# A decoder layer stack in fp32: biases moved to TensorE, table sets loaded on demand, quantised values turned as rounded fp32

## The chip, the core and the metric

The kernel runs on one core of a Trainium2 chip. The metric is the device time of one execution in microseconds (us), given as the median of several runs. One further execution was recorded by the hardware profiler, and all rows below come from it. The engines are TensorE (PE, with its weight loads as PEld), VectorE (DVE), ScalarE (ACT), GpSimd (POOL) and SyncE (SP), which only issues DMAs. Each engine runs its own instructions in order and waits on semaphores.

## What is computed

Two decoder layers with a normalisation after each sub-layer, over x of 32 x 128 tokens x 128 features (all fp32). `_layernorm` has no weights. Cut to its six steps:

```python
x = _layernorm(x + mamba(x))                      # conv over 4 taps, silu, scan over 16 states, gated
x = _layernorm(x + window_attention(x, ctx))      # 16 heads of 8, window of 16 keys, biases bq, bk, bv, bo
x = _layernorm(x + moe(x))                        # 8 experts, top 2, and a shared one, silu
x = _layernorm(x + causal_self_attention(x))      # one head of 128
x = _layernorm(x + merge(softmax(mask(x @ ctx.T / sqrt(128))) @ ctx) + b_merge)
h = gelu(bitlinear(x, w1, b1)); x = _layernorm(x + bitlinear(h, w2, b2))
# bitlinear: rmsnorm, rows rounded to 8 bit, weights to -1, 0, 1, then a product and a bias
```

In the code, the fifth step and the two bitlinears together are the "cross" layer.

## The kernel before

The 32 sequences are worked in 8 groups of 4 (`G`, `NB`), so most tiles are 128 partitions x 512 elements, and those of the scan 128 x 1024 (two halves of 256 channels). A group passes through seven layers, each a generator on each engine: `front` (convolution, step sizes), `scan`, `gates`, `keys`, `window` (windowed attention and the choice of experts), `experts` (experts and the self-attention), `cross`. They form a pipeline over groups: while group g+3 is in its scan, g+2 is in the window layer, g+1 in the experts and g in the cross layer. `run` writes the rounds out: a first front layer alone, rounds that fill the pipeline, a loop over the full rounds, and three rounds that empty it (window, experts and cross; experts and cross; cross alone). In each round an engine takes the pieces of its layers (a piece ends at a `yield`) in the order of the lists in `SLOTS`, written out beforehand. A piece whose layer has no part in a round is left out; the order of the rest stays. So an engine that waits in one piece holds up the pieces behind it.

The scan (`scan_layer`) does, for each of 16 states n: ACT makes `decay` (an Exp over 128 x 1016); DVE multiplies `drive` = du x B, where B comes from PSUM (`b_ps`), runs `tensor_tensor_scan` into the one tile `state`, and multiplies `read` = state x C, where C comes from PSUM (`c_ps`); POOL adds `read` to `y_sum`. DVE's order is scan n, read n, drive n+1. POOL's first add of a group takes `through` = xi x D, which ACT made in the front layer.

The window layer makes values per batch on PE (`xv_ps`); DVE adds the bias row `v_bias` to both halves and writes `v_blk` (L1210, L1211). POOL masks the keys per head (`k_heads`).

The cross layer: DVE masks and shifts the scores, ACT takes Exp, DVE multiplies by 1/sum (L1127), PE turns the weights and multiplies with the context, ACT copies that (`atted`, L991), PE adds x4 and the merge product in PSUM (L758, L759), DVE adds the merge bias (L1350) and normalises. Then come the square on ACT (L1014), its sum on DVE (L1362), and the quantisation: a multiplication with the row's scale and an addition of `MAGIC` = 1.5 x 2^23, which rounds; a second instruction subtracts `MAGIC`, clips at 127 and writes bf16 (`xq`, L1370; `h_q`, L1387). PE turns the bf16 tiles (L767, L791) and ACT copies them out of PSUM (L1020, L1038).

ACT's functions live in table sets. After every Silu (L828, L863, L947) and after the Gelus (L1026) the code asks for the set of Exp and Ln (`preload_act_table_set`, L829, L864, L949, L1027); ahead of each Silu the compiler puts a load of its own.

## Time and profile before

| what | us |
|---|---|
| median of 3 runs (lowest to highest) | 1355.26 (1354.05 to 1356.35) |
| the profiled execution | 1357.67 |
| its span, first to last instruction | 1355.9 |
| DVE busy in the span | 1133.6 |
| PE busy in the span | 908.7 |
| ACT busy in the span | 850.5 |
| POOL busy in the span | 396.6 |

Busy time is time in which an engine worked on an instruction, waits on semaphores left out, but a wait inside an instruction counts as busy. Matmuls are pipelined, so PE's busy time is not time at its peak.

### The profile page before, as it was taken

To read this page: it belongs to the slowest core of one execution; us is meant where nothing else is said; L and a number is where in the kernel's file an instruction comes from. 1 tells how busy PE (TensorE), PEld (TensorE's weight loads), DVE (VectorE), ACT (ScalarE), POOL (GpSimd) and SP (SyncE) were. 2 spreads that over 40 slices of the span, in tenths; PEclk is the share of its full clock that TensorE was granted. 3 is DMA by queue.
4 is the path that set the end of the run, shared out by engine and by line. 5 is a ranking of instruction groups with operands and counts; after the bars stand their busy time and mean duration, and the time that the engine had idled before them with its cause. 6 is when DMAs were issued, how large, how long until landed. Compare 5 with 4: busy or idle time off the path is not lost. (4 is left out here: it accounts for less than half of the span.)

```text
span 1355.9 us, 15636 instructions
## 1 busy us (share of the span) xinstructions
PE 908.7 (67%) x5590; PEld 439.4 (32%) x5590; DVE 1133.6 (84%) x1606; ACT 850.5 (63%) x1146; POOL 396.6 (29%) x206
## 2 busy tenths in 40 slices
PE   0535278548867885788658874886588658857652
PEld 0212033213333433343334333342343233433241
DVE  2399989998989999999989998999989995663535
ACT  0353353457847877788668866786687556766823
POOL 3033434334433532243324332333233322100000
PEclk9957577678977987689779986898679768986855
DMA  5000000000000000000000000000000000000000
GB/s 141 8 8 1 1 7 9 0 8 9 1 0 8 11 1 0 24 11 1 1 24 10 0 0 11 13 10 0 0 16 11 1 0 9 11 1 18 0 8 8
DMA packets 29360, 13.64 MB, mean 10 GB/s; under 512 B 7512, under 2 KB 28912, under 8 KB 29296
## 3 DMA queue, kind: packets, MB, share of 16 engines
q1 hardware_dynamic: 21904, 10.55, 2.9%
q10 hardware_dynamic: 7392, 2.29, 0.7%
q8 instruction: 33, 0.54, 0.2%
q14 instruction: 31, 0.25, 0.1%
HBM read 10.74 MB, written 2.10 MB: 9 GB/s over the span
## 5 line engine op out<-in xcount | busy, mean ns | idle before, releaser
L425 POOL TENSOR_TENSOR y_sum<-y_sum,read 128x1024 f32<-128x1024 f32 x120 | 291.5, 2429 | 499.8 <-DVE read L1176 498.8
L1167 DVE TENSOR_TENSOR_SCAN state<-decay,drive 128x1024 f32<-128x1024 f32 x128 | 325.4, 2542 | 2.5
L875 ACT ACTIVATE decay<-delta,a_neg 128x1016 f32<-128x1016 f32 x128 | 144.5, 1135 | 60.4 <-DVE state L1167 40.8
L1176 DVE TENSOR_TENSOR read<-state,c_ps 128x1024 f32<-128x1024 f32 x128 | 156.1, 1220 | 9.9 <-issue 0.2
L1156 DVE TENSOR_TENSOR drive<-du,b_ps 128x1024 f32<-128x1024 f32 x128 | 155.1, 1211 | 3.9 <-PE b_ps L534 3.8
L439 POOL TENSOR_TENSOR k_heads<-kT,head_mask 128x1280 f32<-128x1280 f32 x32 | 76.0, 2375 | 198.7 <-PE win_ps L594 146.1
L537 PE MATMUL c_ps<-bc_split,sel 96*128 96x512 bf16 x128 | 58.7, 459 | 96.2 <-DVE read L1176 96.2
L534 PE MATMUL b_ps<-bc_split,sel 96*128 96x512 bf16 x128 | 56.1, 438 | 73.3 <-DVE drive L1156 41.7
L680 PE MATMUL two_ps<-x,w_up 128*128 128x512 f32 x128 | 81.0, 718 | 23.7 <-DVE ak L1286 23.6
L947 ACT ACT_TABLE_LOAD x72 | 92.4, 1283 | 1.8 <-issue 0.4
L949 ACT ACT_TABLE_LOAD x72 | 92.4, 1283 | 1.3
L914 ACT ACTIVATE probs<-probs 128x512 f32<-128x512 f32 x64 | 39.5, 624 | 52.9 <-DVE probs L1220 52.9
L594 PE MATMUL win_ps<-k_heads,qT 64*32 64x512 f32 x512 | 70.1, 618 | 0.0
L1286 DVE TENSOR_TENSOR ak<-aq,two_ps 128x512 f32<-128x512 f32 x64 | 43.6, 681 | 29.4 <-PE two_ps L685 29.3
L494 PE MATMUL last_ps<-xT,w_conv 128*128 128x512 f32 x128 | 62.8, 636 | 0.7 <-ACT xT L821 0.7
L682 PE MATMUL two_ps<-ak,w_down 128*128 128x512 f32 x112 | 63.2, 649 | 0.0
L947 ACT ACTIVATE aq<-two_ps,up_col 128x512 f32<-128x512 f32 x64 | 44.0, 687 | 26.2 <-PE two_ps L680 25.6
L537 PEld LDWEIGHTS c_ps<-bc_split,sel 96*128 96x128 bf16 x128 | 13.3, 104 | 138.1 <-DVE read L1176 126.9
L534 PEld LDWEIGHTS b_ps<-bc_split,sel 96*128 96x128 bf16 x128 | 13.2, 103 | 122.1 <-DVE drive L1156 69.3
L603 PE MATMUL win_ps<-ident,probs 128*128 128x128 f32 x256 | 41.3, 295 | 15.7 <-ACT probs L914 15.7
L1218 DVE TENSOR_REDUCE top<-win_ps 128x8 f32<-128x512 f32 x64 | 43.9, 686 | 6.1 <-PE win_ps L594 5.9
L1220 DVE TENSOR_TENSOR probs<-win_ps,top 128x512 f32<-128x512 f32 x64 | 44.3, 692 | 2.2
(311 smaller groups left out, 1955.1 us busy)
## 6 DMA issues: line engine op xcount, KB each, us to landing
x_in<-in_x SPq DMA_DIRECT2D x8, 256.0 KB, 2.9
ctx_win<-in_ctx SPq DMA_DIRECT2D x8, 256.0 KB, 3.0
out_x<-out_tok SPq DMA_DIRECT2D x8, 256.0 KB, 2.3
ctx_tok<-in_ctx ACTq DMA_DIRECT2D x7, 256.0 KB, 2.9
last_tiles<-in_L_attn_conv_w SPq DMA_DIRECT2D x1, 512.0 KB
w_up<-in_L_ffn_up_w SPq DMA_DIRECT2D x1, 512.0 KB
w_down<-in_L_ffn_down_w SPq DMA_DIRECT2D x1, 512.0 KB
last_tiles<-in_L_ffn_w SPq DMA_DIRECT2D x2, 256.0 KB
```

Of the source, the lines that this page charges most:

```text
L425: pool.tensor_tensor(y_sum[:], y_sum[:], read[:, n % 2], ALU.add).then_inc(sem("y_sum"), 1)
L439: pool.tensor_tensor(k_heads[:], kT[:, b].unsqueeze(1).broadcast_to([P, PAIRS, PAD + L]), head_mask[:].unsqueeze(2).broadcast_to([P, PAIRS ...
L534: pe.matmul(b_ps[:], sel[:, n], bc_split[:], start=True, stop=True).then_inc(sem("b_ps"), 1)
L537: pe.matmul(c_ps[:], sel[:, NS + n], bc_split[:], start=True, stop=True).then_inc(sem("c_ps"), 1)
L594: mm = pe.matmul(win_ps[u][QB * c:QB * c + QB, :], qT[rows_u, b * L + QB * c:b * L + QB * c + QB], k_heads[rows_u, :, QB * c:QB * c + KW], ...
L680: pe.matmul(two_ps[1][:], w_up[:, i - 1], x2[:], start=True, stop=True).then_inc(sem("up_ps"), 1)
L875: act.activation(decay[:, n % 2, :, 1:], delta[:].rearrange("p h (b t) -> p (h b) t", b=NB)[:, :, 1:], ACT.Exp, scale=a_neg[:, n:n + 1]).t ...
L947: act.activation(hid[:], two_ps[1][:], ACT.Silu, bias=up_col[:, i - 1:i] if i else shu_col[:]).then_inc(sem("hid"), 1)
L949: act.preload_act_table_set("natural_log_exp_and_others")
L1156: dve.tensor_tensor(drive[:], du[:], b_ps[:].unsqueeze(1).broadcast_to(both), ALU.mult).then_inc(sem("drive"), 1)
L1167: dve.tensor_tensor_scan(state[:].rearrange("p h t -> p (h t)"), decay[:, n % 2].rearrange("p s t -> p (s t)"), drive[:].rearrange("p h t ...
L1176: dve.tensor_tensor(read[:, n % 2], state[:], c_ps[:].unsqueeze(1).broadcast_to(both), ALU.mult).then_inc(sem("read"), 1)
```

## The change

- *Biases.* The value bias and the merge bias are each split into three bf16 rows on DVE once at the start (`bias_split`), and PE adds them into PSUM with a matmul of ones (`rows_1`; `rows_pad` leaves out the padding of the first block). DVE's value adds become ACT copies of PSUM into `v_blk`; DVE's merge add goes, and the x4 part of the merge is issued ahead of the wait for `atted`.
- *Softmax of the cross layer.* The weights stay unscaled; 1/sum is applied by ACT as it copies `atted`, in four pieces.
- *Sum of squares.* After the normalisation it follows from variance and deviation: two 128x4 products instead of a square on ACT and a sum on DVE.
- *Quantised values.* The subtraction of `MAGIC` and the bf16 tile go: PE turns the rounded fp32 values, and ACT subtracts `MAGIC` as it copies them out of PSUM into bf16.
- *Scan.* `state` has two buffers and DVE's order becomes scan n, drive n+1, read n. `through` goes: ACT writes xi x D into `y_sum` itself, in the scan layer, and POOL adds all 16 reads to it.
- *Table sets.* A helper `table` asks for a set only where the last one asked for was another; the loads after each Silu go.
- *Order.* All lists of `SLOTS` are new, as pieces came and went. The front layer's convolution now waits for `x5`, as the merge result stays in PSUM until it is normalised.

```diff
     "pool": {
-        "window": (0, 2, 5, 9),
-        "scan": (1, 3, 4, 6, 7, 8, 10, 11, 12, 13, 14, 15, 16, 17, 18, 19),
+        "scan": (0, 2, 4, 5, 6, 8, 9, 11, 12, 13, 14, 15, 16, 17, 18, 19),
+        "window": (1, 3, 7, 10),
...
-        "window": (0, 9, 12, 13, 14, 18, 19, 23, 25, 33, 37, 38, 40, 47, 48, 52, 58, 68, 73, 80, 83, 91, 92, 100, 101, 102),
-        "scan": (1, 2, 3, 4, 5, 6, 7, 11, 15, 16, 21, 22, 26, 27, 28, 31, 32, 36, 39, 42, 44, 45, 49, 50, 53, 54, 55, 56,
-            60, 61, 64, 65, 66, 69, 70, 71, 72, 78, 79, 82, 85, 86, 90, 95, 97, 99, 103, 104, 106),
-        "cross": (8, 10, 20, 30, 35, 43, 51, 59, 74, 75, 81, 84, 88, 94, 96, 105, 108),
-        "experts": (17, 24, 29, 34, 41, 46, 57, 62, 67, 76, 89, 93, 98, 107),
-        "front": (63, 77, 87),
+        "window": (0, 9, 18, 19, 25, 30, 32, 33, 39, 42, 43, 44, 49, 50, 55, 56, 68, 74, 77, 79, 81, 82, 86, 88, 90),
+        "scan": (1, 2, 4, 5, 8, 10, 11, 12, 13, 14, 15, 20, 22, 23, 26, 29, 31, 35, 36, 37, 38, 40, 41, 45, 47, 48, 51,
+            52, 53, 58, 63, 64, 70, 72, 76, 78, 84, 89, 91, 92, 93, 94, 95, 96, 97, 98, 99, 100, 104),
+        "cross": (3, 6, 16, 21, 27, 28, 60, 66, 67, 69, 71, 75, 83, 101, 103),
+        "experts": (7, 17, 24, 34, 46, 57, 62, 65, 73, 80, 85, 87, 102, 105),
+        "front": (54, 59, 61),
...
+        "cross": (0, 2, 9, 18, 21, 24, 30, 39, 60, 64, 65, 67, 68, 74, 76, 77, 79, 81, 84, 86, 89, 91, 98),
+        "experts": (1, 6, 17, 28, 31, 43, 52, 57, 61, 69, 72, 78, 80, 82, 87, 97, 99, 100),
+        "keys": (3, 13),
+        "scan": (4, 7, 10, 11, 20, 22, 33, 34, 44, 50, 51, 63, 83, 88, 95, 96, 101),
+        "window": (5, 8, 16, 19, 25, 26, 27, 29, 32, 35, 36, 37, 38, 40, 45, 46, 47, 48, 53, 55, 56, 59, 62, 66, 70, 71,
+            75, 85, 90, 94),
+        "gates": (12, 14, 15),
+        "front": (23, 41, 42, 49, 54, 58, 73, 92, 93),
...
-                        pool.tensor_tensor(y_sum[:], y_sum[:], read[:, n % 2], ALU.add).then_inc(sem("y_sum"), 1)
                     else:
-                        pool.wait_ge(sem("through"), g + 1)
-                        if not first:
-                            pool.wait_ge(sem("wout_ps"), g)
-                        pool.tensor_tensor(y_sum[:], through[:], read[:, 0], ALU.add).then_inc(sem("y_sum"), 1)
+                        pool.wait_ge(sem("y_start"), g + 1)
+                    pool.tensor_tensor(y_sum[:], y_sum[:], read[:, n % 2], ALU.add).then_inc(sem("y_sum"), 1)
...
                 def values(b):
+                    if first and b == 0:
+                        pe.wait_ge(sem("bias_split"), 5)
                     for c in range(BLOCKS):
+                        if c == 0:
+                            pe.matmul(win_ps[1][:, 0:D], rows_pad[:].rearrange("p u k -> p (u k)"), bias_split[:, 0],
+                                      start=True, stop=False, skip_group_check=True)
+                        if c == 1:
+                            pe.matmul(win_ps[1][:, D:], rows_1[:], bias_split[:, 0:1].broadcast_to([SPLIT, BLOCKS - 1, D]),
+                                      start=True, stop=False, skip_group_check=True)
                         for p in (0, KW):
                             mm = pe.matmul(win_ps[1][p:p + KW, c * D:(c + 1) * D], ctxT[:, b, QB * c:QB * c + KW],
-                                           wt["xv"][:], start=True, stop=True)
+                                           wt["xv"][:], start=False, stop=True, skip_group_check=True)
...
+                pe.matmul(last_ps[0][:], rows_1[:], bias_split[:, 1:2].broadcast_to([SPLIT, NB, D]), start=True, stop=False,
+                          skip_group_check=True)
+                for b in range(NB):
+                    pe.matmul(last_ps[0][:, b * D:(b + 1) * D], x4[:, b * L:(b + 1) * L], ident[:], start=False, stop=False,
+                              skip_group_check=True)
                 pe.wait_ge(sem("atted"), g + 1)
                 for b in range(NB):
-                    pe.matmul(last_ps[0][:, b * D:(b + 1) * D], x4[:, b * L:(b + 1) * L], ident[:], start=True, stop=False)
-                    mm = pe.matmul(last_ps[0][:, b * D:(b + 1) * D], atted[:, b], wt["wm"][:], start=False, stop=True)
+                    mm = pe.matmul(last_ps[0][:, b * D:(b + 1) * D], atted[:, b], wt["wm"][:], start=False, stop=True,
+                                   skip_group_check=True)
                 mm.then_inc(sem("merge_ps"), 1)
                 yield
 
-                pe.wait_ge(sem("xq"), g + 1)
+                pe.wait_ge(sem("ri"), g + 1)
                 if beside_front:
                     pe.wait_ge(sem("dt_used"), (g + 4) * HALVES + 1)
                 for b in range(NB):
-                    mm = pe.transpose(last_psb[1][:, b * L:(b + 1) * L], xq[:, b], ident_b[:])
+                    mm = pe.transpose(last_ps[1][:, b * L:(b + 1) * L], ri[:, b], ident[:])
                 mm.then_inc(sem("xqT_ps"), 1)
...
-                    pe.wait_ge(sem("h_q"), g * NB + b + 1)
+                    pe.wait_ge(sem("h_ri"), g * NB + b + 1)
                     for k in range(HK):
-                        mm = pe.transpose(last_psb[1][:, k * P:(k + 1) * P], h_q[:, b, k * P:(k + 1) * P], ident_b[:])
+                        mm = pe.transpose(last_ps[1][:, k * P:(k + 1) * P], h_act[:, b, k * P:(k + 1) * P], ident[:])
...
+            loaded = []
+
+            def table(name):
+
+                if loaded != [name]:
+                    act.preload_act_table_set(name)
+                    loaded[:] = [name]
...
+                    table(SILU)
                     act.wait_ge(sem("up_ps"), g * (EXPERTS + 1) + i + 1)
                     act.activation(hid[:], two_ps[1][:], ACT.Silu, bias=up_col[:, i - 1:i] if i else shu_col[:]
                                    ).then_inc(sem("hid"), 1)
-                    act.preload_act_table_set("natural_log_exp_and_others")
...
             def scan_layer(g, first=False, last=False):
+                if not first:
+                    act.wait_ge(sem("wout_ps"), g)
+                for h in range(HALVES):
+                    mm = act.activation(y_sum[:, h], xi[:, h], ACT.Copy, scale=d_col[:, h:h + 1])
+                mm.then_inc(sem("y_start"), 1)
                 for n in range(NS):
-                    if n:
-                        yield
+                    yield
                     if n < NS - 1:
...
+                    yield
+                    act.wait_ge(sem("xv_ps"), g * NB + b + 1)
+                    if b:
+                        act.wait_ge(sem("xo_ps"), g * NB + b)
+                    v = win_ps[1][:].rearrange("p (c i u d) -> p c i u d", c=BLOCKS, i=PAIRS, u=2)
+                    act.activation(v_blk[0:KW, :, :, 0:HD], v[0:KW, :, :, 0], ACT.Copy)
+                    act.activation(v_blk[KW:P, :, :, VC:VC + HD], v[KW:P, :, :, 1], ACT.Copy).then_inc(sem("v_blk"), 1)
...
-                act.activation(atted, last_ps[1][:].rearrange("p (b d) -> p b d", b=NB), ACT.Copy).then_inc(sem("atted"), 1)
+                act.wait_ge(sem("cross_inv"), g + 1)
+                for b in range(NB):
+                    mm = act.activation(atted[:, b], last_ps[1][:, b * D:(b + 1) * D], ACT.Copy, scale=cross_sum[:, b:b + 1])
+                mm.then_inc(sem("atted"), 1)
...
-                    act.activation(hqT[:, b % 2], last_psb[1][:, 0:HID].rearrange("p (k t) -> p k t", k=HK), ACT.Copy
-                                   ).then_inc(sem("hqT"), 1)
+                    act.activation(hqT[:, b % 2], last_ps[1][:].rearrange("p (k t) -> p k t", k=HK), ACT.Identity,
+                                   bias=magic_off[:]).then_inc(sem("hqT"), 1)
...
-                    if n or not first:
-                        dve.wait_ge(sem("read"), g * NS + n)
-                    dve.tensor_tensor_scan(state[:].rearrange("p h t -> p (h t)"),
+                    if n >= 2 or not first:
+                        dve.wait_ge(sem("read"), g * NS + n - 1)
+                    dve.tensor_tensor_scan(state[:, n % 2].rearrange("p h t -> p (h t)"),
                                            decay[:, n % 2].rearrange("p s t -> p (s t)"),
                                            drive[:].rearrange("p h t -> p (h t)"), 0.0, ALU.mult, ALU.add
                                            ).then_inc(sem("state"), 1)
+                    if n < NS - 1:
+                        yield
+                        dve.wait_ge(sem("state"), g * NS + n + 1)
+                        make_drive(g, n + 1)
                     yield
                     dve.wait_ge(sem("c_ps"), g * NS + n + 1)
                     dve.wait_ge(sem("state"), g * NS + n + 1)
                     if n >= 2:
                         dve.wait_ge(sem("y_sum"), g * NS + n - 1)
-                    dve.tensor_tensor(read[:, n % 2], state[:], c_ps[:].unsqueeze(1).broadcast_to(both), ALU.mult
+                    dve.tensor_tensor(read[:, n % 2], state[:, n % 2], c_ps[:].unsqueeze(1).broadcast_to(both), ALU.mult
                                       ).then_inc(sem("read"), 1)
-                    if n < NS - 1:
-                        yield
-                        make_drive(g, n + 1)
...
-                    dve.wait_ge(sem("xv_ps"), g * NB + b + 1)
-                    v = win_ps[1][:].rearrange("p (c i u d) -> p c i u d", c=BLOCKS, i=PAIRS, u=2)
-                    vb = v_bias[:].rearrange("p c (i u d) -> p c i u d", i=PAIRS, u=2)
-                    dve.tensor_tensor(v_blk[0:KW, :, :, 0:HD], v[0:KW, :, :, 0], vb[0:KW, :, :, 0], ALU.add)
-                    dve.tensor_tensor(v_blk[KW:P, :, :, VC:VC + HD], v[KW:P, :, :, 1], vb[KW:P, :, :, 1], ALU.add
-                                      ).then_inc(sem("v_blk"), 1)
                     for u in range(2):
...
-                weigh("cross", cross_w, cross_sum, g)
+                shift("cross", cross_w, cross_w, cross_top, g * 2)
+                yield
+                dve.wait_ge(sem("cross_exp"), g + 1)
+                dve.tensor_reduce(cross_sum[:], cross_w, X, ALU.add).then_inc(sem("cross_step"), 1)
+                dve.wait_ge(sem("cross_step"), g * 2 + 2)
+                dve.reciprocal(cross_sum[:], cross_sum[:]).then_inc(sem("cross_inv"), 1)
                 yield
                 dve.wait_ge(sem("merge_ps"), g + 1)
-                dve.tensor_tensor(merged, by_batch(last_ps[0][:]), bm_row[:].unsqueeze(1).broadcast_to([P, NB, D]), ALU.add
-                                  ).then_inc(sem("merged"), 1)
-                dve.wait_ge(sem("merged"), g + 1)
-                token_stats(1)
-                yield
-                token_norm(1, x5, "x5")
+                token_stats(1, by_batch(last_ps[0][:]))
+                yield
+                dve.wait_ge(sem("token_rs"), g * 2 + 1)
+                dve.tensor_tensor(ss[:], mv[:, :, 1], rs[:], ALU.mult).then_inc(sem("quant_step"), 1)
+                dve.wait_ge(sem("quant_step"), g * 11 + 1)
+                dve.tensor_tensor(ss[:], ss[:], rs[:], ALU.mult).then_inc(sem("ss1"), 1)
+                token_norm(1, x5, by_batch(last_ps[0][:]), "x5")
...
-                dve.wait_ge(sem("sq5"), g + 1)
-                dve.tensor_reduce(ss[:], sq5, X, ALU.add).then_inc(sem("ss1"), 1)
-                yield
-                dve.wait_ge(sem("quant_step"), g * 10 + 1)
+                dve.wait_ge(sem("quant_step"), g * 11 + 2)
                 quant_scale(1)
                 for b in range(NB):
                     mm = dve.tensor_scalar(ri[:, b], x5[:, b], qs[:, b:b + 1], MAGIC, ALU.mult, ALU.add)
                 mm.then_inc(sem("ri"), 1)
-                dve.wait_ge(sem("ri"), g + 1)
-                dve.tensor_scalar(xq[:], ri, MAGIC, 127.0, ALU.subtract, ALU.min).then_inc(sem("xq"), 1)
...
-                for b in range(NB):
-                    dve.wait_ge(sem("h_ri"), g * NB + b + 1)
-                    dve.tensor_scalar(h_q[:, b], h_act[:, b], MAGIC, 127.0, ALU.subtract, ALU.min).then_inc(sem("h_q"), 1)
...
+            dve.memset(rows_1[:], 0.0)
+            dve.memset(rows_pad[:], 0.0)
+            dve.tensor_copy(bias_split[:], bias_f).then_inc(sem("bias_split"), 1)
+            dve.wait_ge(sem("bias_split"), 1)
+            for i in range(3):
+                dve.memset(rows_1[32 * i:32 * i + 1], 1.0)
+                dve.memset(rows_pad[32 * i:32 * i + 1, :, PAD:], 1.0)
+            dve.tensor_tensor(bias_rest, bias_f, bias_split[:], ALU.subtract).then_inc(sem("bias_split"), 1)
+            dve.wait_ge(sem("bias_split"), 2)
+            dve.tensor_copy(bias_split[32:64], bias_rest[32:64])
+            dve.tensor_copy(bias_split[64:96], bias_rest[64:96]).then_inc(sem("bias_split"), 1)
...
```

## Rows read from the trace of the kernel before

**Rows 1.** The page, busy time and share of the span of each engine.
```profile
PE 908.7 (67%) x5590; PEld 439.4 (32%) x5590; DVE 1133.6 (84%) x1606; ACT 850.5 (63%) x1146; POOL 396.6 (29%) x206
```
**Rows 2.** Stretches: length, then busy PE, PEld, DVE, ACT, POOL; granted clock, DMA, GB/s.
```profile
67.60:165.00 97.40, 38.24 (x70) 12.38 (x70) 93.93 (x54) 39.45 (x42) 35.59 (x15) 0.62 0.01 3
165.00:414.60 249.60, 173.68 (x1146) 77.08 (x1146) 229.33 (x236) 144.58 (x180) 98.00 (x40) 0.78 0.02 5
414.60:1126.80 712.20, 530.87 (x3454) 262.58 (x3454) 677.71 (x974) 515.18 (x695) 242.58 (x101) 0.83 0.03 7
1126.80:1355.90 229.10, 146.01 (x866) 77.58 (x866) 115.01 (x297) 137.88 (x207) 9.29 (x4) 0.74 0.03 8
```
**Rows 3.** Groups on DVE: count, busy us, mean ns, idle time before them.
```profile
L1176 DVE TENSOR_TENSOR read<-state,c_ps 128x1024 f32<-128x1024 f32 x128 | 156.1, 1220 | 9.9 <-issue 0.2
...
L1211 DVE TENSOR_TENSOR v_blk<-win_ps,v_bias 64x256 f32<-64x256 f32 x32 | 13.7, 428 | 0.4
...
L1387 DVE TENSOR_SCALAR last_tiles<-last_tiles 128x512 bf16<-128x512 f32 x32 | 11.3, 417 | 0.0
...
L1127 DVE TENSOR_TENSOR last_tiles<-last_tiles,cross_sum 128x512 f32<-128x512 f32 x8 | 5.7, 713 | 0.3
...
L1328 DVE TENSOR_TENSOR peak<-peak,rr 128x4 f32<-128x4 f32 x16 | 2.5, 156 | 3.8 <-ACT rr L1007 3.8
```
**Rows 4.** The scans alone (L1167) in two stretches: length, busy DVE, clock, DMA.
```profile
67.60:165.00 97.40, 50.91 (x16) 0.62 0.01 3
165.00:414.60 249.60, 82.11 (x32) 0.78 0.02 5
```
**Rows 5.** In order of time, DVE and POOL: start us, length us, instruction.
```profile
72.54 2.29 DVE L1167 TENSOR_TENSOR_SCAN state<-decay,drive 128x1024 f32<-128x1024 f32 x1
74.93 1.22 DVE L1176 TENSOR_TENSOR read<-state,c_ps 128x1024 f32<-128x1024 f32 x1
76.07 1.22 DVE L1156 TENSOR_TENSOR drive<-du,b_ps 128x1024 f32<-128x1024 f32 x1
77.32 3.42 DVE L1167 TENSOR_TENSOR_SCAN state<-decay,drive 128x1024 f32<-128x1024 f32 x1
...
165.33 1.22 DVE L1147 TENSOR_TENSOR delta<-sp_abs,sp_relu 128x1024 f32<-128x1024 f32 x1
166.58 3.26 DVE L1149 TENSOR_TENSOR du<-delta,xi 128x1024 f32<-128x1024 f32 x1
...
76.24 2.35 POOL L430 TENSOR_TENSOR y_sum<-through,read 128x1024 f32<-128x1024 f32 x1 [61.60 <-DVE read L1176]
...
165.29 3.47 POOL L425 TENSOR_TENSOR y_sum<-y_sum,read 128x1024 f32<-128x1024 f32 x1 [3.54 <-DVE read L1176]
```
**Rows 6.** Groups on PE: columns as in rows 3.
```profile
L603 PE MATMUL win_ps<-ident,probs 128*128 128x128 f32 x256 | 41.3, 295 | 15.7 <-ACT probs L914 15.7
...
L685 PE MATMUL two_ps<-comb_split,sel 96*128 96x512 bf16 x64 | 25.3, 395 | 11.4 <-ACT aq L947 11.1
...
L791 PE MATMUL last_ps<-ident_b,last_tiles 128*128 128x128 bf16 x128 | 18.4, 291 | 15.0 <-DVE last_tiles L1387 15.0
...
L758 PE MATMUL last_ps<-ident,x 128*128 128x128 f32 x64 | 13.5, 296 | 0.7 <-ACT last_tiles L991 0.7
```
**Rows 7.** Groups on ACT: columns as in rows 3.
```profile
L947 ACT ACT_TABLE_LOAD x72 | 92.4, 1283 | 1.8 <-issue 0.4
...
L991 ACT ACTIVATE last_tiles<-last_ps 128x512 f32<-128x512 f32 x8 | 4.7, 583 | 4.3 <-PE last_ps L753 4.3
```
**Rows 8.** In order of time after the last scan, ACT and PE.
```profile
1254.54 1.28 ACT L947 ACT_TABLE_LOAD   x1
...
1258.48 1.28 ACT L947 ACT_TABLE_LOAD   x1
...
1311.68 1.12 PE L748 MATMUL last_ps<-ident,last_tiles 128*128 128x128 f32 x4 [5.22 <-DVE last_tiles L1127]
```
**Rows 9.** In order of time ahead of the first scan, DVE.
```profile
61.10 0.69 DVE L1133 TENSOR_TENSOR resid_scan<-last_ps,bc_next 96x512 f32<-96x512 f32 x1 [14.08 <-ACT bc_next L832]
```

139 lines of the change are left out of this document (69 added, 70 removed).

## The prediction

> **What bounds the kernel now.** I read the views in this order. The busy times of the whole span come first [rows 1]: VectorE (DVE) is busy for 84% of it. Such a mean mixes stages, so the next view cuts the span where a group's scan starts [rows 2]. Until 1126.8 us DVE is busy nearly throughout: 93.93 of 97.40 us in the first scan, 229.33 of 249.60 in the next two, and 677.71 of 712.20 in the five rounds that also hold the cross layer. So a round is 142.4 us long and DVE idles for 6.9 of them, while TensorE (PE) is busy for 106.2 and ScalarE (ACT) for 103.0. From 1126.8 on no scan is left, DVE is busy half the time, and the end comes from chains that pass from engine to engine. Third, the groups of DVE instructions by line [rows 3] price what the change takes away. Fourth, DVE and GpSimd (POOL) in order of time [rows 5] show something that busy time hides: a scan that takes 2.28 us by itself (below) is recorded at 3.42 when a POOL add is under way as it begins. The add of 76.24 ends at 78.59 and the scan of 77.32 at 80.74, 2.15 us later. The scan stood still for 1.14 us.
>
> So before 1126.8 us a microsecond of DVE work is worth nearly a microsecond of time, and after it a microsecond on the chain is.
>
> **The change part by part: the five full rounds.** Per group DVE loses the two value adds of each batch, 2 x 13.7/8 = 3.43 us by the row of one of them; three fp32 passes over 128x512 of 0.69 us on average (the product with 1/sum, whose row stands in [rows 3], the merge bias, the sum of squares), 2.07 us; and five bf16 conversions, four of h_q at 11.3/8 = 1.41 and one of xq like one of them, 0.42. That is 7.33 us. Two tiny products for the sum of squares come in, at the 0.16 of the 128x4 product in [rows 3], so 7.0 net. Each scan step now runs scan, next drive, read, with two state buffers. The read no longer waits for the scan just before it, a gap of 9.9/128 = 0.077 us, but the drive does, as `drive` has one buffer: the gap moves and I count nothing for it. So 7.0 us a round, 35 in five.
>
> What takes this work over has to stay hidden. ACT gets eight value copies a group. The nearest rows are a 128x512 copy out of PSUM at 0.58 us [rows 7] and the DVE form of the same piece at 0.42 [rows 3]; I take 0.4, 3.2 us. The attention copy in four pieces adds an estimated 0.5, the square that goes saves about 0.6. Against this, table loads fall. Today each Silu and Gelu stands between two loads, 26 a round at 1.283 us [rows 7]. Counting changes of set along the new ACT order gives 15 that are asked for, and 5 more if the scan's Exp, which asks for nothing, needs a load after a Silu: 15 to 20. So ACT falls by 5 to 11 us, to 98 at most of some 135. While DVE's 128.5 us cover it, ACT costs nothing; with that cover gone, the 3.2 us a round.
>
> PE gets more. A fp32 transpose costs 41.3/128 = 0.32 us and a bf16 one 18.4/128 = 0.14 [rows 6]; 20 a group change over, 3.6 us. The value bias is 512 bf16 columns a batch in two matmuls and the merge bias 512 more: by the 0.395 us of that form [rows 6] 5 x 0.4 = 2 us, 3 if splitting costs. So PE rises by about 6 us, to 112 of 135, which is 83%: under DVE, but its waits now reach DVE sooner. I charge nothing in the sum and keep 4 us a round for the range.
>
> **The scan's collision with POOL.** In the old order the drive stands between read and scan, so POOL's add, released by the read, is halfway through when the scan starts. In the new order the scan follows the read directly in the first stage, and in 11 of 16 steps elsewhere. Which of the two starts first then decides. The read of 74.93 ends at 76.15 and the add starts at 76.24; a DVE instruction that waits for nothing starts before its predecessor's end, as the drive of 76.07 does. At 165 us there is a direct case [rows 5]: DVE's delta, two SBUF inputs, is not slowed (1.22 us), the POOL add of 165.29 takes 3.47 instead of 2.35, and DVE's du waits in its turn (3.26). So I expect DVE to win, POOL to wait out the scan, and its add to run beside drive and read; the drive of 76.07 ran beside an add in 1.22 us, so it isn't slowed. Drive plus read is 2.4 us, the add 2.35, so little is left over; I take 0.1 us a step.
>
> First stage: the scans take 50.91 us [rows 4]; at 2.28 each (the 2.29 of the very first one, before any add, in [rows 5] bears this out) 16 make 36.5. So 14.4 come back, less 1.5: 12.9 us. Next two stages: 82.11 against 73.0, 9.1 too long; where a filler stands between read and scan POOL still comes first, so I take half, 4.6, plus 6.9 of value adds: 11.5. In the five rounds I change nothing here.
>
> The Trainium skill states this too: by "SBUF — State Buffer", section "Who interferes with whom", a DVE instruction with two SBUF inputs and a GpSimd one that reads SBUF exclude each other, and the first to issue holds the port. The rows at 165 us agree (3.47 against 2.35).
>
> **The last 229 us.** The final cross layer is one chain. Its transposes no longer wait for sum, reciprocal and product (0.7 + 0.2 + 0.7 = 1.6); the x4 half of the merge goes ahead of its wait (13.5/8 = 1.7, [rows 6]); off the chain also go the merge bias (0.7), squares and sum less the products (0.9), the xq conversion (0.5), and, ahead of the first h transposes, three roundings and a conversion at about 0.4 (1.6). Against that: the attention copy +0.5, and five sets of four fp32 transposes at 1.12 us [rows 8], some 0.5 more each than four bf16 ones, +2.5. Net -4. In the stage before, the last experts share the engines with another cross layer and step every 3.94 us (loads at 1254.54 and 1258.48, [rows 8]), of which two loads and a Silu make 3.3. Without the pair, PE, Silu, spread and product set an estimated 3.15; five such steps and the first three give 4 to 5, the cross chain's savings 4: -9. The stage with the last window layer: -5. Together -18. Bounds: 0, if the new order of pieces puts other waits in, and -32, if all 16 loads that go there (of 42, 20 us) and 12 us of chain come off.
>
> The bias rows are split on DVE before the first scan, about ten small instructions; DVE is idle for 14.08 us there [rows 9], which covers them. Uncovered they cost 2 us.
>
> **Sum.** 35 + 12.9 + 11.5 + 18 = 77.4 us off a span of 1355.9: 1278.5. The profiled execution took 1357.67, 1.8 more than its span, and the median of the runs shown lies 2.4 below it: 1277.9.
>
> **The rivals.** *Another engine takes DVE's place.* PE is in order and at 83%, and ACT begins a round with seven pieces ahead of the second decay, among them the start of y_sum, which waits for the output projection of the group before. If DVE waits 4 us more in each of seven stages and the tail gives nothing, 28 + 18 are lost: 1324. For it speaks PE's share; against it that ACT gets lighter and that DVE's idle time is 6.9 us a round in all.
>
> *POOL starts first (slower).* If the add starts ahead of a directly following scan, each such pair costs the add's 2.35 us. In the first stage that is 1.2 a step more than the 1.14 of now, so +18 instead of -13: 31 lost. In the seven other stages 77 pairs x 2.35 = 181. That gives 1278 + 212 = 1490. From 77/2.35 = 33 of the 92 pairs on, the kernel is slower. Against it: the rows at 165 us, and the 0.09 us between the read's end and the add.
>
> *More comes back than busy time.* Some of DVE's idle time is waits for the value matmuls, which ACT now takes. If 3 us go in each of five rounds and the tail gives its 32: 1278 - 15 - 14 = 1249.
>
> *No change.* The DVE work taken out would have to come back as waits one for one; nothing in the rows does that.
>
> **Chances.** Forecast 0.62, another engine in the way 0.22, more comes back 0.09, POOL first 0.05, no change 0.02. The range for 8 in 10 reaches nearly to the second case and past the third, whose idle time could go further (3 us more in each of five rounds, 1234): 1236 to 1320. Faster by over 0.2% (2.7 us, about what a measurement of this kernel can tell from no change) 0.92, within it 0.02, slower 0.06: POOL's case, and one in a hundred for a new order of pieces that costs all the gain.
>
> **What would show it.** Right: rounds near 135 us with DVE busy for 128.5; scans of the first stage near 2.3 us, with the POOL adds beside them recorded at about 4.6; that stage at 84.5 us; 20 or 15 table loads a round; a tail near 211. Wrong: scans at 4.5 us (POOL first); DVE idle for over 10 us a round with PE or ACT as releaser; rounds above 140; a tail above 225. It would also fail if the value copies on ACT came late and held up the scores behind them in the window layer: PE's wait for v_blk ahead of the second score shows that.

## The result, and the profile after

The changed kernel takes 1278.59 us (median of four runs, 1277.45 to 1280.89) against 1354.65 for the kernel before beside it (1348.48 to 1356.35): a ratio of 0.9448, interval 0.9415 to 0.9481. The profiled execution took 1277.91 us, its span is 1276.4. The forecast was 1278. That the number is met so closely is luck: of the four terms of the sum two were too small and two too large, by 3.5 to 5.4 us each, and these errors cancel.

First the busy times of the span, the row that answers to [rows 1]:

```profile
PE 888.7 (70%) x5648; PEld 425.1 (33%) x5662; DVE 1065.7 (83%) x1505; ACT 809.9 (63%) x1174; POOL 553.4 (43%) x207
```

Then the span cut where [rows 2] cut it, at DVE's copy `bc_split` ahead of a group's scan and at the last product with the gates: the first scan, the next two, the five rounds, the rest. Columns are the stretch and its length, the busy times of PE, PEld, DVE, ACT and POOL with their instruction counts, and the granted clock.

```profile
66.50:145.70 79.20, 35.61 (x70) 11.54 (x70) 77.57 (x54) 36.52 (x39) 63.21 (x15) 0.65 0.01 4
145.70:389.20 243.50, 167.23 (x1160) 74.41 (x1160) 217.37 (x220) 140.16 (x186) 137.64 (x42) 0.79 0.02 5
389.20:1069.90 680.70, 525.23 (x3494) 255.50 (x3505) 649.37 (x904) 498.75 (x722) 332.06 (x101) 0.85 0.03 8
1069.90:1276.40 206.50, 140.72 (x871) 73.92 (x873) 101.88 (x271) 121.14 (x205) 9.29 (x4) 0.83 0.03 8
```

The first stage gave 97.40 - 79.20 = 18.2 us, the next two 6.1, the five rounds 31.5, the tail 22.6, and the setup ahead of them 1.1: 79.5 together. In the middle stages DVE lost 12.0 us of work, but its idle time rose from 20.3 to 26.1 us. In the rounds it lost 28.3 and idles 31.3 in place of 34.5.

Next the groups of DVE instructions by line (count, busy us, mean ns, then idle time just before them and what ended it), answering to [rows 3], with two that grew:

```profile
L1219 DVE TENSOR_TENSOR_SCAN state<-decay,drive 128x1024 f32<-128x1024 f32 x128 | 309.0, 2414 | 2.0 <-issue 1.0 <-ACT decay L895 0.3
L1208 DVE TENSOR_TENSOR drive<-du,b_ps 128x1024 f32<-128x1024 f32 x128 | 155.6, 1215 | 10.5 <-PE b_ps L533 7.9
L1232 DVE TENSOR_TENSOR read<-state,c_ps 128x1024 f32<-128x1024 f32 x128 | 155.3, 1213 | 0.7
...
L1169 DVE TENSOR_TENSOR last_tiles<-last_tiles,cross_top 128x512 f32<-128x512 f32 x8 | 14.1, 1758 | 0.3
...
L1197 DVE COPY bc_split<-bc_next 96x512 bf16<-96x512 bf16 x8 | 5.5, 693 | 5.9 <-ACT bc_next L869 5.9
```

The read's gap of 9.9 us is gone (0.7); the drive's idle time rose from 3.9 to 10.5, most of it a wait for PE. The scans alone, in the first three stretches ([rows 4] has the first two of before; the third was 192.38 then):

```profile
67.60:145.70 78.10, 36.55 (x16) 0.65 0.01 4
145.70:389.20 243.50, 79.51 (x32) 0.79 0.02 5
389.20:1069.90 680.70, 192.93 (x80) 0.85 0.03 8
```

And DVE and POOL in order of time in the first stage, the place of [rows 5] (start, duration):

```profile
76.07 2.28 DVE L1219 TENSOR_TENSOR_SCAN state<-decay,drive 128x1024 f32<-128x1024 f32 x1
78.39 1.22 DVE L1208 TENSOR_TENSOR drive<-du,b_ps 128x1024 f32<-128x1024 f32 x1
79.53 1.21 DVE L1232 TENSOR_TENSOR read<-state,c_ps 128x1024 f32<-128x1024 f32 x1
80.66 2.28 DVE L1219 TENSOR_TENSOR_SCAN state<-decay,drive 128x1024 f32<-128x1024 f32 x1
```

```profile
76.24 4.27 POOL L429 TENSOR_TENSOR y_sum<-y_sum,read 128x1024 f32<-128x1024 f32 x1 [61.58 <-DVE read L1232]
80.82 4.28 POOL L429 TENSOR_TENSOR y_sum<-y_sum,read 128x1024 f32<-128x1024 f32 x1 [0.31 <-DVE read L1232]
```

The scan starts 0.17 us before the add; it takes 2.28 us, and the add is recorded at 4.27, which is what is left of the scan and then some 2.2 of its own. A step is 80.66 - 76.07 = 4.59 us. Most of the rise in POOL's busy time, from 396.6 to 553.4 us, is such waiting, as the number of its instructions rose by one. In the whole kernel nine of the 128 scans take more than 2.5 us (3.2 to 4.4), and each of these starts while an add is already under way.

The table loads of ACT, by line: those asked for, and those in front of the scan's Exp that nothing asks for.

```profile
L816 ACT ACT_TABLE_LOAD x122 | 156.5, 1283 | 2.9 <-PEq L1460 0.8
...
L895 ACT ACT_TABLE_LOAD x34 | 43.6, 1283 | 0.6
```

In a full round that is 15 and 5, so 20 where there were 26.

One round does not fit. By the starts of delta, the rounds with a front layer take 132.8 to 135.4 us (140.1 to 144.8 before), but the last, which has none, 142.3 up to the product with the gates (141.7 before). Its windows of 8 us, columns as above, and the longest of DVE's waits in it (total, times, longest):

```profile
975.00:983.00 8.00, 3.70 (x67) 2.48 (x70) 7.90 (x9) 5.06 (x8) 6.86 (x3) 0.50 0.00 0
983.00:991.00 8.00, 8.00 (x54) 3.31 (x46) 5.98 (x7) 2.58 (x4) 5.97 (x2) 0.50 0.01 2
991.00:999.00 8.00, 6.32 (x48) 2.53 (x50) 5.58 (x6) 7.00 (x9) 3.58 (x2) 0.71 0.00 0
```

```profile
DVE top L1266 <- PE win_ps L601: 5.1, 3, 3.5
```

PE is busy for 3.70 of 8 us, the granted clock stands at 0.50 (the lower level, 1.2 GHz), and the scores that come next run at it while DVE idles. A second part of this round's length lies behind its last scan: from that scan's end to the product with the gates 5.4 us pass before the change and 9.2 after it. Most of the difference is one wait of DVE (3.1 us, the longest of the two counted here):

```profile
DVE x L1160 <- ACT squares_two L835: 3.5, 2, 3.1
```

### The profile page after: what moved, and what is told of

Its sections match the earlier page's. It is cut to its first block and busy times, and to the rows that moved or that the text cites. A ratio compares the mean times of both kernels' runs of the same rounds, so it can differ in the third digit from the quotient of the medians.

```text
span 1276.4 us, 15811 instructions
## 1 busy us (share of the span) xinstructions
PE 888.7 (70%) x5648; PEld 425.1 (33%) x5662; DVE 1065.7 (83%) x1505; ACT 809.9 (63%) x1174; POOL 553.4 (43%) x207
## 5 line engine op out<-in xcount | busy, mean ns | idle before, releaser
L429 POOL TENSOR_TENSOR y_sum<-y_sum,read 128x1024 f32<-128x1024 f32 x128 | 466.8, 3647 | 438.5 <-DVE read L1232 437.4
L1219 DVE TENSOR_TENSOR_SCAN state<-decay,drive 128x1024 f32<-128x1024 f32 x128 | 309.0, 2414 | 2.0 <-issue 1.0
L1208 DVE TENSOR_TENSOR drive<-du,b_ps 128x1024 f32<-128x1024 f32 x128 | 155.6, 1215 | 10.5 <-PE b_ps L533 7.9
L687 PE MATMUL two_ps<-x,w_up 128*128 128x512 f32 x128 | 75.0, 669 | 15.9 <-DVE ak L1334 15.9
L533 PE MATMUL b_ps<-bc_split,sel 96*128 96x512 bf16 x128 | 58.9, 460 | 16.7 <-DVE bc_split L1197 13.1
L689 PE MATMUL two_ps<-ak,w_down 128*128 128x512 f32 x112 | 60.2, 621 | 0.0
L951 ACT ACTIVATE pT<-win_ps 128x512 f32<-128x512 f32 x64 | 37.6, 596 | 28.5 <-PE win_ps L610 27.9
L610 PEld LDWEIGHTS win_ps<-ident,probs 128*128 128x128 f32 x256 | 31.6, 151 | 41.3 <-ACT probs L947 34.3
```

What stands on the lines that cost most here:

```text
L429: pool.tensor_tensor(y_sum[:], y_sum[:], read[:, n % 2], ALU.add).then_inc(sem("y_sum"), 1)
L610: mm = pe.transpose(win_ps[u][:, i * P:(i + 1) * P], probs[:, 2 * pair:2 * pair + 2].rearrange("p h k -> p (h k)"), ident[:])
L687: pe.matmul(two_ps[1][:], w_up[:, i - 1], x2[:], start=True, stop=True).then_inc(sem("up_ps"), 1)
L689: pe.matmul(two_ps[0][:], w_down[:, i - 2], hid_w[:], start=False, stop=False)
L1208: dve.tensor_tensor(drive[:], du[:], b_ps[:].unsqueeze(1).broadcast_to(both), ALU.mult).then_inc(sem("drive"), 1)
L1219: dve.tensor_tensor_scan(state[:, n % 2].rearrange("p h t -> p (h t)"), decay[:, n % 2].rearrange("p s t -> p (s t)"), drive[:].rearrange( ...
```

## The experiments

All are edits of the changed kernel but two, which edit the kernel before. The edits are shown cut, some lines of them in words. Times are medians; stretches come from the profiled execution and are cut as above.

**The order put back.**

```
 scan n; yield
-drive n+1; yield
-read n (waits c_ps, state, y_sum)
+read n (waits c_ps, state, y_sum); yield
+drive n+1
```

> The changed kernel, with the read of each scan step put ahead of the next drive again (scan, read, drive, as before the change); the two state buffers and everything else stay. Theory (the new order gains by the port that DVE and POOL share): the POOL add is halfway when the next scan starts, so the 16 scans of the first stage go from 36.6 back to about 51 us and that stage from 79 to 94 to 97; the next two stages gain or lose 2 to 3, the five rounds about nothing: 1293 to 1300 us in all. Rival (the port is beside the point, the stage became shorter by work that left DVE): first stage within 2 us of 79, and the whole within 3 us of the changed kernel.

1412.24 us, 134 more than the changed kernel and 4.2% above the kernel before (ratio 1.0421, 1.0382 to 1.0461). The first stage went from 79.2 to 99.2 us, its 16 scans from 36.6 to 52.35, a little more than the port theory gave (94 to 97 and 51); but the middle took 20 us more and the five rounds 90, where it had said "2 to 3" and "about nothing". The rounds' row, DVE's scans and POOL's adds:

```profile
429.10:1199.50 770.40, 561.52 (x3494) 268.67 (x3505) 716.84 (x905) 500.47 (x722) 236.91 (x101) 0.80 0.03 7
```

```profile
L1219 DVE TENSOR_TENSOR_SCAN state<-decay,drive 128x1024 f32<-128x1024 f32 x128 | 377.1, 2946 | 7.9 <-ACT decay L895 4.0
...
L429 POOL TENSOR_TENSOR y_sum<-y_sum,read 128x1024 f32<-128x1024 f32 x128 | 304.4, 2378 | 679.3 <-DVE read L1228 635.8 <-ACT y_sum L903 43.0
```

The instructions are the same, yet DVE is recorded busy for 67 us more in the rounds, 35 of them in scans (227.96 for 192.93): now the adds run undisturbed (2378 ns for 3647) and DVE stands. Much of the rest is in other instructions with two inputs behind a read, even small ones such as these five, which took 0.8 us in the changed kernel:

```profile
L1406 DVE TENSOR_TENSOR ss<-ss,rs 128x4 f32<-128x4 f32 x5 | 11.7, 2342 | 0.2
```

The other 22 of the 90 us are idle time of DVE, the largest part of it waits for PE's products (9.2 us more at ak). The Trainium skill has the rule behind it: "SBUF — State Buffer", section "Who interferes with whom", says that issue order, and not an operation's shape, decides who blocks. The rows of the scan agree, 2414 against 2946 ns for one on average. The rival falls.

**The new order alone, in the kernel before.**

```
-state = sb("state", [P, HALVES, T])
+state = sb("state", [P, 2, HALVES, T])
-scan n; read n; drive n+1
+scan n; drive n+1; read n
(left out here: the two tiles made smaller to make room)
```

> The kernel before, with nothing of the change but the scan step's order: scan, next drive, read, with two state buffers. To make room in SBUF, the tile that starts y_sum is bf16 and the mask's constant is one column read again and again (eight adds and eight masked copies, out of some 1500 DVE and POOL instructions). Theory (the order's gain is the port that DVE and POOL share, and does not hang on the rest of the change): the 16 scans of the first stage go from 50.9 to 36.6 us and that stage from 97.4 to about 79; the next two stages gain 2 to 5; the five rounds, whose scans are at 2.40 us already, change by less than 3 us each: 1325 to 1340 us in all. Rival (in the rounds too the order decides, as putting it back into the changed kernel cost 20 us a round): rounds 5 to 15 us away from 142.4, in either direction, because the places of the pieces on DVE were made for the old order.

1486.16 us, 9.6% slower than the kernel before (1.0924 to 1.0998). Its scans do what the port theory says (36.54 us in the first stage, 2344 ns on average where the changed kernel has 2414), and the time goes elsewhere:

```profile
L1156 DVE TENSOR_TENSOR drive<-du,b_ps 128x1024 f32<-128x1024 f32 x128 | 156.1, 1219 | 95.8 <-PE b_ps L534 91.6
```

The drive, which had idled 3.9 us in all, waits 91.6 for PE's spread of B: PE makes the spreads of B and C where its list of places has them, and that list was made for the old order, in which the drive comes last (a reading of the code; no run changes a list alone). In the rounds DVE's busy time rose too, from 678 to 702 us, although the scans fell from 192.4 to 185.0. So a round costs 165 us. The rival was right in kind (rounds far from 142.4), its 5 to 15 us too small. With the run before it: the order and the lists of places belong together, and the new lists with the old order, or the new order with the old lists, lose some 130 us, by different waits. Which places matter was not tested.

**Exp's table loaded again behind every Silu and Gelu.**

```
 act.activation(hid[:], two_ps[1][:], ACT.Silu, ...)
+act.preload_act_table_set(EXP_LN); loaded[:] = [EXP_LN]
(likewise behind xi, g_res and the four Gelu)
```

> The changed kernel, with Exp's table loaded again behind every Silu and Gelu, as before the change: 26 loads in a full round in place of 20, 206 or so in all. Theory (ACT is covered by DVE in the rounds, and is on the chain in the tail): rounds within 1 us of 134.5, ACT busy 8 us more in each, the tail 5 to 9 us longer: 1283 to 1289. Rival (fewer loads are also what shortened the rounds): six loads of 1.28 us come back in each round, 7 us a round, 35 to 45 us in all: above 1310.

1386.58 us, 108 more. The rounds took 742.8 us for 680.7, although ACT's busy time rose by only 37 of them; the middle 271.7 for 243.5 with 9 us of ACT; the tail 13 more. The theory that ACT is covered by DVE falls; the rival was right in kind, and its 35 to 45 us were less than half of it. How a load turns into more than its own time shows in the stage after the first, whose loads sit at the gates. ACT in order of time:

```profile
167.07 0.60 ACT L885 ACTIVATE g_res<-last_ps 128x512 f32<-128x512 f32 x1 [0.18 <-PE last_ps L525]
167.69 1.28 ACT L886 ACT_TABLE_LOAD   x1
168.98 0.69 ACT L922 ACTIVATE kT<-win_ps,xbk_col 128x512 f32<-128x512 f32 x1
169.69 1.28 ACT L816 ACT_TABLE_LOAD   x1
170.98 0.60 ACT L885 ACTIVATE g_res<-last_ps 128x512 f32<-128x512 f32 x1
171.60 1.28 ACT L886 ACT_TABLE_LOAD   x1
172.89 0.60 ACT L890 ACTIVATE x_centred<-last_ps 128x512 f32<-128x512 f32 x1
173.38 0.68 ACT L936 ACTIVATE qT<-win_ps,xbq_col 128x512 f32<-128x512 f32 x1
```

qT starts at 173.38, at 169.85 without the three loads. PE needs it for what comes next. Its windows of 9.6 us:

```profile
164.80:174.40 9.60, 4.59 (x13) 1.71 (x14) 9.38 (x7) 8.98 (x10) 4.65 (x2) 0.95 0.00 1
174.40:184.00 9.60, 9.17 (x42) 3.12 (x41) 3.53 (x5) 3.36 (x5) 4.09 (x2) 0.50 0.00 0
184.00:193.60 9.60, 8.70 (x101) 4.75 (x101) 9.55 (x8) 4.28 (x8) 8.69 (x4) 0.50 0.10 29
```

PE is busy for 4.59 of the 9.6 us (8.05 in the changed kernel), the granted clock then falls to 0.50 and stays there for 19 us, and DVE, which waits for the scores, is busy for 3.53 of 9.6. 3.5 us of lateness became 10.5 us of stage. That the rounds lost their time in the same way is not shown: this is one stage. The rounds are even longer than before the change (742.8 for 712.2 us) with the same number of loads, so the loads alone don't explain the price; that the new lists were made without them is a likely reason, untested.

**DVE work put back.**

```
+if u == 0:
+    for k in range(2):
+        dve.tensor_reduce(spare[:, 2 * b + k], w_up[:, 2 * k:2 * k + 2], X, ALU.add)
```

> The changed kernel, with DVE work put back where the value adds were: two sums over 128 x 256 of a weight into a spare tile ahead of the first score maximum of each batch, eight instructions a group, an estimated 3.4 us; nothing reads the result. Theory (a microsecond of DVE is worth a microsecond until the scans end): 2.5 to 3.4 us a round and for the middle stages, in all 18 to 26 us: 1297 to 1305. Rival (the rounds are by now as long as what DVE waits for, so that the work goes into its idle time): under 8 us, below 1287.

1288.95 us, 10 more. The work came to 2.4 us a group, less than estimated. The middle stages and the rounds:

```profile
146.30:390.20 243.90, 165.60 (x1160) 73.58 (x1160) 222.23 (x235) 140.31 (x186) 137.62 (x42) 0.80 0.02 5
390.20:1077.90 687.70, 523.99 (x3494) 256.05 (x3505) 661.69 (x944) 499.43 (x722) 332.08 (x101) 0.85 0.03 8
```

In the rounds 12.3 us of DVE cost 7.0; in the middle 4.9 cost 0.4. By the starts of delta, the four rounds with a front layer are 9.0 us longer for 9.8 of DVE, and the last is 2.0 shorter in spite of its 2.5, with less waiting for the scores. So each theory holds in one place: DVE still sets the rounds with a front layer, and no longer the middle stages.

**Turns in bf16 again.**

```
+dve.tensor_scalar(xq[:], ri, MAGIC, 127.0, ALU.subtract, ALU.min)   # and four for h_q
-pe.transpose(last_ps[1][...], ri[:, b], ident[:])
+pe.transpose(last_psb[1][...], xq[:, b], ident_b[:])
```

> The changed kernel, with the rounded values turned as bf16 again: DVE takes the offset off and cuts at 127 into a bf16 tile (one 128 x 512 pass for xq, four for h_q, in a group), TensorE turns bf16, and ACT's copies are plain. Theory (DVE time is what counts): 1.4 to 1.9 us a round more from DVE, in the tail 0 to 3 us more: 1284 to 1292. Rival (the fp32 transposes hold PE up by 3.6 us a round, and this is what keeps the rounds at 134.5 in place of 132): no longer than the changed kernel, 1272 to 1279.

1295.73 us, 17 more. The rounds took 692.3 us (11.6 more, with 9.1 more of DVE), the tail 212.0 (5.5 more). The rival falls: bf16 transposes bring no gain that shows. The conversions cost more than their DVE time in the rounds, and more in the tail than the theory had, so the total lies 4 us above its range.

**DVE work alone taken from the kernel before.**

```
-dve.tensor_tensor(v_blk[0:KW, :, :, 0:HD], v[0:KW, :, :, 0], vb[0:KW, :, :, 0], ALU.add)
+dve.tensor_tensor(v_blk[0:KW, 0:1, :, 0:HD], v[0:KW, 0:1, :, 0], vb[0:KW, 0:1, :, 0], ALU.add)
(likewise its other half; w times 1/sum and the sum of squares over two columns)
```

> The kernel before, with DVE work alone taken out: the value adds over one block of four, the product with 1/sum of the cross layer and its sum of squares over two columns (the rest of those results is left out), an estimated 3.4 us a group; order, tables and TensorE stay. Theory (before the change a microsecond of DVE is a microsecond of time until the scans end): 3 to 3.4 us a round, 15 to 17 in five, 3 to 5 in the middle stages, 1 to 2 in the tail: 1331 to 1337 us. Rival (DVE's time comes back in part as waits, as the work added to the changed kernel cost only 57% of itself in the rounds and nothing in the middle): 8 to 10 in the rounds, 0 in the middle: 1343 to 1347.

1339.67 us, a ratio of 0.9877 (0.9858 to 0.9897). Its rounds:

```profile
412.90:1115.30 702.40, 529.00 (x3449) 259.61 (x3454) 667.56 (x974) 514.71 (x695) 242.83 (x101) 0.82 0.03 7
```

DVE is busy for 10.2 us less there than in [rows 2], and the rounds are 9.8 shorter. In the four stretches DVE lost 16.9 us (2.1 us a group, not the 3.4 estimated, which is why the total falls between the two forecasts); the medians are 16 us apart, the profiled executions 12.7, as 4.8 of DVE in the tail gave 1.2 of time there. Before the change DVE's time did set the rounds, as the prediction read it.

**PE filled in the last round.**

```
+for count in (0, 4, 4, 2, 2, 2):     # at the front layer's places, in the round that has none
+    for k in range(count):
+        pe.matmul(last_ps[1][:], w_conv[:, k, 0:P], xT[:, :, k:k + L], start=True, stop=True)
```

> The changed kernel, with fourteen matmuls of 128 x 512 whose results nothing reads, put in TensorE's order in the last round with a scan, where the front layer stands in the other rounds. Theory (that round takes 142.4 us against 134.5 because TensorE pauses there, its granted clock falls to 0.50 at 975 us, and the scores that follow run at that clock and hold DVE up): that round 135 to 138 us, 5 to 7 less in all. Rival (the round is longer for another reason, such as the order of its pieces, and the extra matmuls only stand in the way): 142 or more, no gain or a loss of 1 to 4 us.

1272.18 us (1267.16 to 1276.66), ratio 0.9372 (0.9349 to 0.9396). The round took 137.5 us, and its windows where the clock had fallen read:

```profile
976.00:984.00 8.00, 8.00 (x27) 3.96 (x26) 7.93 (x9) 4.03 (x5) 6.87 (x3) 1.00 0.00 0
984.00:992.00 8.00, 7.91 (x111) 3.36 (x109) 7.77 (x9) 5.86 (x10) 7.20 (x2) 1.00 0.01 2
992.00:1000.00 8.00, 8.00 (x103) 4.56 (x102) 7.93 (x10) 6.87 (x9) 6.65 (x3) 1.00 0.01 2
```

DVE's wait for the scores is gone. Useless work on PE made the round 5 us shorter, so the pause and the clock behind it were the cause of these 5 us; the 9.2 us behind the last scan stay. The profiled execution, the slowest of the five, is only 1.2 us shorter than that of the changed kernel, as its tail, which the edit does not touch, took 208.7 us for 206.5.

**PE filled in the middle stages.** Pairs of the same matmul, 8 of them at the end of the first stage and 15 in each of the next two.

```
+"fill": (84.5, 88.5, 91.5, 93.5, 95.5, 98.5, 101.5, 103.5, ..., 109.5, 113.5),
+pe.wait_ge(sem("dt_used"), ...)   # then two matmuls into last_ps[1] at each place
```

> The changed kernel, with pairs of matmuls of 128 x 512 whose results nothing reads put into TensorE's order: between the last 9 scan pieces of the first stage, and in 15 places of the second half of each of the next two stages. Theory (those stages gained less than DVE lost because TensorE starts each at a granted clock of 0.50 and runs the output projection and the scores' chain at it, while DVE idles 11.6 and 14.9 us there): the clock at 146 to 155 and 261 to 269 us goes from 0.50 to near 1.00, DVE's idle time in the two stages falls by 4 to 8 us, 1270 to 1275 us in all. Rival (the pairs stand ahead of the spreads that DVE's drive waits for, or the chain there is latency and not clock): no gain, up to 5 us slower.

1296.3 us, 18 more than the changed kernel on the same chip (1278.38). The clock did rise, at both places that the theory named:

```profile
146.00:154.00 8.00, 3.08 (x11) 1.37 (x10) 7.87 (x6) 1.74 (x2) 5.85 (x2) 1.00 0.06 17
...
262.00:270.00 8.00, 6.41 (x17) 2.59 (x16) 7.71 (x6) 0.00 (x0) 5.39 (x3) 1.00 0.00 0
```

```profile
DVE drive L1222 <- PE b_ps L536: 15.6, 13, 4.5
```

But the three stages took 81.3, 124.9 and 134.1 us for 79.6, 116.0 and 127.0. DVE idles 18 us more in them, most of it in waits for PE: the drive for its spreads (15.6 us for 7.8 without the pairs), the rest for products of the window layer and the self-attention. PE works in order, so the spreads and these products came behind the pairs; no run puts the pairs elsewhere. The rival was right, and its price larger than it said. Here the higher clock was worth less than the time that the pairs took.

**The shift in Exp.**

```
-dve.tensor_tensor(cross_w, cross_w, cross_top broadcast, ALU.subtract)
+dve.tensor_scalar(cross_top[:], cross_top[:], -1.0, None, ALU.mult)
+for b in range(NB): act.activation(cross_w[:, b], cross_w[:, b], ACT.Exp, bias=cross_top[:, b:b + 1])
```

> The changed kernel, with the 128 x 512 subtraction of the cross layer's maximum taken from DVE: DVE only turns the sign of the four maxima, and ACT's Exp takes them as its bias, in four pieces. Theory (that subtraction reads two SBUF tiles right behind a read, so that it waits out a POOL add: 1.76 us recorded in place of 0.69): 1.4 to 1.6 us of DVE a group, at what DVE is worth in the rounds (57 to 100%) 0.8 to 1.6 a round, and 0.4 in the tail: 4 to 8 us less in all. Rival (the tiny sign turn behind the same read waits for the same add, and ACT's three extra starts cost as much): within 2 us of the changed kernel.

1275.97 us (1275.05 to 1277.28), 2 to 3 less, which the scatter of the changed kernel's ten runs (1270.88 to 1280.89) covers. The sign turn of four columns waits for the POOL add as the subtraction did:

```profile
L1397 DVE TENSOR_SCALAR cross_top<-cross_top 128x4 f32<-128x4 f32 x8 | 9.9, 1235 | 0.3
```

It takes 0.17 us in the tail, where no add runs, and 1.83 in the last round. Even so the five rounds are 6.5 us shorter, nearer to the theory, but for another reason than it gave: in the rounds the subtraction's place gives 2.6 us of DVE and the scans 8.3 (184.6 for 192.9). One scan of each round had lost to an add in the changed kernel, and no longer does. POOL and DVE in the second round, first in the changed kernel, then here:

```profile
548.81 2.36 POOL L429 TENSOR_TENSOR y_sum<-y_sum,read 128x1024 f32<-128x1024 f32 x1
549.03 4.29 DVE L1219 TENSOR_TENSOR_SCAN state<-decay,drive 128x1024 f32<-128x1024 f32 x1
...
549.56 2.62 DVE L1221 TENSOR_TENSOR_SCAN state<-decay,drive 128x1024 f32<-128x1024 f32 x1
549.99 4.35 POOL L429 TENSOR_TENSOR y_sum<-y_sum,read 128x1024 f32<-128x1024 f32 x1
```

In the changed kernel the add follows a mask of the keys on POOL that ends just before the scan starts, and so the add is first; here the mask ends 1.2 us later, and the scan is first. That is luck, as the edit did not aim at it. The tail is 3.1 us longer; as an unedited tail took 208.7 us in the run with PE filled in the last round, the edit is not shown to be the reason. The total lies between the two.

**Both.** The filled last round and the shift in Exp, the second in the rounds only (`if beside_gates`).

> The changed kernel, with the fourteen extra matmuls in the last round with a scan, and the cross layer's subtraction done by ACT's Exp in the five rounds alone (the tail keeps DVE's). Theory (the two gains have different causes, 4.8 us in the last round by the clock and 1.3 us in each of five rounds by the port, and the 3 us that the second one lost in the tail stay away): 1264 to 1269 us. Rival (the rounds' gain was the end of another wait, and the two do not add): 1270 to 1274.

1269.45 us (1268.89 to 1273.23), ratio 0.937 (0.9341 to 0.94): the lowest median of all, and 9 us below the changed kernel on the same chip, whose ratio there was 0.9413 (0.9383 to 0.9444); the two intervals still overlap. In the profiles the five rounds are 12.2 us shorter than that kernel's (668.8 for 681.0), and the tail is as long, 206.5. The total lies between the two forecasts, on the edge of either.

**All three.**

> The changed kernel, with the extra matmuls in the last round and in the middle stages, and the subtraction by ACT's Exp in the five rounds. Theory: the sum of the parts, 1258 to 1266 us. Rival (the extra matmuls in the middle only stand in the way): at or above the kernel with the other two alone.

1288.66 us, 19 above the run with two of them: the extra matmuls in the middle cost the same again. The rival holds.

**The changed kernel again.**

> The changed kernel itself once more, unaltered, to stand beside the three others on the same chip: 1276 to 1281 us by either theory.

1278.38 us (1270.88 to 1280.43).

## Why the prediction came out, step by step

The mechanisms named for the first stage and the rounds are the ones that the runs show; the sizes are not, and two steps failed, the one for the middle stages and the one on ACT's cover.

**First stage, -12.9 forecast, -18.2 measured.** The mechanism is the one forecast: DVE starts first, the scans are at 2.28 us, POOL waits them out, and the drive behind them isn't slowed. Two sizes were off. The 1.5 us charged as left over did not come. And "the gap moves and I count nothing for it" was wrong here: the read's gap went and none came at the drive, so that in this stage DVE idles 1.6 us for 3.5. A bf16 cast that an add had held up (1.66 us, now 0.80) makes 0.9 of the rest; what is left, about 1 us, is in no single line.

**Next two stages, -11.5 forecast, -6.1 measured.** This step failed. The scans gave 2.6 us for the 4.6 put down. DVE's work fell by 12.0 us in all, as much as forecast, but half of it came back as waits: the forecast took a microsecond of DVE for a microsecond of time here too, and the run with DVE work put back shows that 4.9 us cost 0.4. This is the rival of another engine in DVE's place, come true in two stages. What DVE waits for is PE (ak 5.4 us and the drive 4.0 in the third stage), at a granted clock of 0.50 at the start of each stage; but raising that clock by extra matmuls, at the places tried, made it worse. Whether these stages could be shortened by the clock without anything in the way was not tried, and stays open.

**Five rounds, -35 forecast, -31.5 measured.** DVE's busy time fell by 28.3, not 35: in all five rounds the cross layer's subtraction reads two SBUF tiles right behind a read and waits out the add (2.35 to 2.44 us for 0.69), and the copy bc_split ahead of the first of them is held up as well (2.01 us for 0.28). That is the price of POOL being second: it is then busy when DVE's next instruction of this kind comes. By the starts of delta, which leave that copy out, the first four rounds are 7.3 to 10.6 us shorter; the last gained nothing. "Its waits now reach DVE sooner", said of PE, was charged nothing; in the last round it came true through the clock, and 5 us came back when PE was kept busy; the 4 us more behind the last scan stay, and what makes them was not tested.

**ACT's cover.** "While DVE's 128.5 us cover it, ACT costs nothing" failed. ACT's cover is an average over a round; in the stage shown with the loads back, a load ahead of what PE waits for made PE pause, and the fall of the clock made more of it. In that run a round costs 12 us more for 7.5 of ACT. So part of what the rounds gained they seem to owe to the six loads that went, which the sum had at nothing; the runs do not say how much. The count itself held: 20 a round, 5 of them in front of the scan's Exp. That an Exp behind a Silu needs a load is what the 34 loads at that line show. The Trainium skill, "ScalarE: Activation LUTs", section "Table sets: the hidden batching unit", says that functions are loaded in named sets; the rows agree.

**POOL starts first.** Forecast at 0.05 and 1490 us, it did not come: it happens at nine scans, not at 33 or more. But its mechanism is real: with the new lists of places and the old order, DVE waits for POOL and the kernel is slower than before. The prediction took the collision in the rounds as unchanged; the scans' 192.93 us for 192.38 bear that out in total, and only for the order and the lists together; they are not the same collisions, and one scan of each round still cost 2 us, as the shift in Exp showed.

**Tail, -18 forecast, -22.6 measured.** By the starts of the masked copy, the stage with the last window layer gave 7.4 us (5 forecast), the one with the last experts 11.6 (9), the final cross layer 3.5 (4). With the table loads back the tail is 13 us longer, 9.4 of it in the first of these stages and 3.3 in the second; the forecast had put 4 to 5 us of loads into the second. So the sum is near, but its parts lie elsewhere.

## What to carry to other kernels

Where two engines share a port, look at who is under way when the other is released, not at busy times: the same instructions differed by 22% on a scan. An order written out by hand is one edit with the lists that place its pieces; here either half of it was far worse than none. And a filler for TensorE pays where nothing urgent stands behind it, so look for the pause whose clock costs something, and for what would queue behind the filler.

## What the hardware showed that was not expected

A multiplication of 128 x 4 elements with one input in SBUF took 1.83 us beside a POOL add, and 0.17 without: being small does not spare an instruction the wait for the add. Fourteen matmuls whose results nobody reads made a kernel 5 us faster, by holding the granted clock at 1.00 over 24 us in which it had stood between 0.50 and 0.71. And 37 us of table loads in the rounds cost 62 us of time.
